# GpSimd adds a batch's seven flag blocks into one ahead of TensorE's counting and ranking products

**Profiler page.** One profiled execution on the slowest core, in us unless ns is written; L12 is line 12 of the kernel. 1 busy time (PEld: TensorE's weight loads), 2 busy tenths in 40 slices (PEclk: granted clock), 3 DMA queues, 4 the chain that ended last, 5 costly groups with the idle time before them and its releaser, 6 DMA issues. The chain is left out here.

```text
span 3716.3 us, 41623 instructions
## 1 busy us (share of the span) xinstructions
PE 2692.6 (72%) x10366; PEld 2022.3 (54%) x10366; DVE 2114.3 (57%) x4931; ACT 1237.4 (33%) x2686; POOL 2173.3 (58%) x2117
## 2 busy tenths in 40 slices
PE   5889987466666585775765757757768656599996
PEld 2777766244444353554554545535545444488885
DVE  7888987244444555556555465554555544766521
ACT  1111110243433342332433333334334332355542
POOL 0555555666666666666666666666666664356643
PEclk9666665688887887887877878878878777699998
DMA  3110130534443443453453334444443334566555
GB/s 106 33 34 28 34 96 6 104 99 99 97 100 94 101 100 95 99 111 101 100 109 99 96 94 100 110 98 104 106 103 93 99 98 143 178 163 138 112 96 115
DMA packets 418835, 361.73 MB, mean 97 GB/s; under 512 B 252024, under 2 KB 359936, under 8 KB 418368
## 3 DMA queue, kind: packets, MB, share of 16 engines
q0 software_dynamic: 106752, 246.86, 25.7%
q1 hardware_dynamic: 303376, 104.43, 12.5%
q10 hardware_dynamic: 8496, 8.09, 0.7%
HBM read 291.46 MB, written 67.59 MB: 97 GB/s over the span
## 5 line engine op out<-in xcount | busy, mean ns | idle before, releaser
L776 POOL DMA_INDIRECT rows<-support,t_dst x1624 | 1566.3, 964 | 907.9 <-issue 435.9
L946 PE MATMUL ps<-rows,hot 128*128 128x256 f32 x3248 | 995.2, 464 | 587.5 <-DVE R L1588 443.6
L1588 DVE TENSOR_TENSOR R<-R,ps 128x256 f32 x1624 | 683.5, 421 | 1098.2 <-issue 524.5
L946 PEld LDWEIGHTS ps<-rows,hot 128*128 128x128 f32 x3248 | 734.9, 235 | 839.3 <-issue 687.9
L1252 ACT ACTIVATE hot<-is_low,t_w 128x128 f32<-128x128 bf16 x1624 | 688.8, 512 | 280.6 <-remote 108.4
L750 POOL DMA_INDIRECT slots<-rec,st_pos x224 | 307.2, 1371 | 335.8 <-issue 151.3
L890 PE MATMUL ps<-spread,piece 128*104 128x64 bf16 x1568 | 302.3, 369 | 26.1 <-DVE spread L1488 26.1
L890 PEld LDWEIGHTS ps<-spread,piece 128*104 128x104 bf16 x1568 | 302.3, 286 | 32.3 <-DVE spread L1488 28.7
L819 POOL DMA_INDIRECT total<-y_w,zt x112 | 177.4, 1584 | 176.2 <-DVE y_w L1911 106.2
L1124 PE MATMUL ps<-zt_t,w_sel 128*128 128x256 f32 x896 | 206.8, 384 | 5.5 <-issue 3.4
L1136 PE MATMUL ps<-w_all,h_t 128*128 x896 | 205.7, 383 | 3.2 <-DVE y_w L1911 1.9
(11 more groups left out here) (268 smaller groups left out, 2935.7 us busy)
## 6 DMA issues: line engine op xcount, KB each, us to landing
rows<-support,t_dst POOLq DMA_INDIRECT x1624
zt<-routed SPq DMA_DIRECT2D x56, 268.0 KB
xa<-in_x SPq DMA_DIRECT2D x24, 512.0 KB
w_all<-in_L_ffn_W SPq DMA_DIRECT2D x16, 512.0 KB, 10.2
R<-zeros SPq DMA_DIRECT2D x1, 6400.0 KB, 27.2
out<-total SPq DMA_DIRECT2D x1, 6250.0 KB, 22.0
xin<-in_x SPq DMA_DIRECT2D x12, 512.0 KB
support<-sup_sb ACTq DMA_DIRECT2D x12, 512.0 KB
```

Of the source, the lines that this page charges most:

```text
L776: pool.indirect_dma_start(out=rows[h][:, j, :], out_offset=None, in_=support, in_offset=bass.IndirectOffsetOnAxis(ap=t_dst[a][:, col:col + ...
L946: last = pe.matmul(ps[q][:, t * D:(t + 1) * D], lhsT=hot[o][:, q * 2 + t, :], rhs=rows[h][:, q * 2 + t, :], start=True, stop=True)
L1588: dve.tensor_tensor(out=there, in0=there, in1=ps[q][:, t * D:(t + 1) * D], op=ALU.add).then_inc(carried, 1)
```

**Timings so far.**

- time, median of 3: 3712.44 us
- time of the profiled execution: 3718.06 us
- its span in the trace: 3716.3 us
- granted TensorE clock, mean: 0.789
- busy: PE, DVE, ACT, POOL: 2692.6, 2114.3, 1237.4, 2173.3 us
- 224 scatters of the sort (L750): first batch to last: slices 2 to 7 of 40

**Task.**

```python
def _L0_gnn_ref(x, edge_row, edge_col, edge_val, weight, bias):
    support = x @ weight
    msgs = edge_val[:, None] * support[edge_col]
    agg = jax.ops.segment_sum(msgs, edge_row, num_segments=N_NODES)
    return jax.nn.relu(agg + bias + x)
...
xn = _layernorm(x, axis=-1)
x = x + _L0_gnn_ref(xn, src, dst, edge_weight, ...) + _L0_mix_ref(xn[None], ...)[0]
x = x + _L0_ffn_ref(_layernorm(x, axis=-1)[None], ...)[0]
```

**Modification.** GpSimd gets a function that adds the seven flag blocks of a batch into one bf16 tile (two such tiles, used by turns), with six adds of 128 x 392 that wait for one another. TensorE's `ranks` waits for that sum and makes one product with the ones and one with the triangle. GpSimd adds the flags of batches 2i+2 and 2i+3 ahead of the scatters of batches 2i and 2i+1.

```diff
+SUM_SEQ = 2 * (JT - 2)
...
+        sums = [alloc(sorting, f"sums{k}", [P, NB * CH], BF16) for k in range(2)]
...
-            seq = Chain(pool, pool_seq)
+            seq = Chain(pool, pool_seq, pool_passed)
...
+            def add_flags(q, k, kept):
+                wait_apart(pool, oh_done, q + 1 if kept else q + (NQ + 1 - KEPT), pool_passed)
+                if not (isinstance(q, int) and q < 2):
+                    wait_apart(pool, oh_read, q + (NQ - 1), pool_passed)
+                one = [flagged(q, k, kept)[:, j, :, :].rearrange("p b c -> p (b c)") for j in range(JT)]
+                seq(pool.tensor_tensor(out=sums[k][:, :], in0=one[0], in1=one[1], op=ALU.add), apart=True)
+                for j in range(2, JT - 1):
+                    seq(pool.tensor_tensor(out=sums[k][:, :], in0=sums[k][:, :], in1=one[j], op=ALU.add), apart=True)
+                pool.tensor_tensor(out=sums[k][:, :], in0=sums[k][:, :], in1=one[JT - 1], op=ALU.add).then_inc(sums_done, 1)
+
             def pair(i, nb, nxt, kept):
-                for k in range(2):
-                    scatter(i * 2 + k, k)
-
-            over_sort(pool, None, 0, pair)
+                if nb or nxt:
+                    add_flags(i * 2 + 2, 0, kept == 2)
+                scatter(i * 2, 0)
+                if nb or nxt:
+                    add_flags(i * 2 + 3, 1, kept == 2)
+                scatter(i * 2 + 1, 1)
+
+            for q in range(2):
+                add_flags(q, q, True)
+            over_sort(pool, seq, SUM_SEQ, pair)
...
-            def ranks(q, k, kept):
-                if not kept:
-                    pe.wait_ge(oh_done, q + (NQ + 1 - KEPT))
+            def ranks(q, k):
+                pe.wait_ge(sums_done, q + 1)
                 if not (isinstance(q, int) and q == 0):
                     pe.wait_ge(t1v_done, q)
-                for j in range(JT):
-                    pe.matmul(ps[0][:, 0:NB * CH], lhsT=ones_bf[:, :], rhs=flat(q, k, j, kept), start=(j == 0), stop=(j == JT - 1))
-                for j in range(JT):
-                    last = pe.matmul(ps[1][:, 0:NB * CH], lhsT=tri_bf[:, :], rhs=flat(q, k, j, kept), start=(j == 0), stop=(j == JT - 1))
-                last.then_inc(oh_read, 1)
+                pe.matmul(ps[0][:, 0:NB * CH], lhsT=ones_bf[:, :], rhs=sums[k][:, :], start=True, stop=True)
+                pe.matmul(ps[1][:, 0:NB * CH], lhsT=tri_bf[:, :], rhs=sums[k][:, :], start=True, stop=True).then_inc(oh_read, 1)
```

More of the change, by code:

```diff
@@ L397, in program @@
         idx_done = sem("idx_done")
+        sums_done = sem("sums_done")
         t1v_done = sem("t1v_done")
@@ L912, in pair @@
             def pair(i, nb, nxt, kept):
-                ranks(i * 2 + 1, 1, kept >= 1)
+                ranks(i * 2 + 1, 1)
                 if nb > 1:
@@ L919, in pair @@
                 if nb or nxt:
-                    ranks(i * 2 + 2, 0, kept == 2)
+                    ranks(i * 2 + 2, 0)
                 if nxt:
@@ L925, in _ @@
             pe.wait_ge(mixw_in, 16 * MIXW_DMAS)
-            ranks(0, 0, True)
+            ranks(0, 0)
             turn(0, GB)
```

**Outcome.** The kernel now needs 2.9% more time.

The change made the kernel slower: 3823.67 us (median of 10 runs, 3810.74 to 3847.22) against 3722.03 us for the kernel before (median of 10 runs, 3699.75 to 3734.86); ratio 1.0287, 95% interval 1.0254 to 1.0319, so about 102 us. The profiled execution's span is 3813.6 us, 97 us above the one before.

What follows compares the result with a forecast made beforehand. VectorE was taken to pace the sort at about 20 us a batch. GpSimd's adds of 193 us exceed its 146 us of gaps by 47 us; the prediction took +43 us, so 3755 us, range 3695 to 3830.

Steps and rivals of the forecast that it cites:

- The main cause: In the sort, GpSimd becomes the longest engine; late scatters and sums hold up ScalarE, TensorE and VectorE; +43 us taken.
- the sum of the added work against GpSimd's gaps: In the sort, 168 GpSimd adds take 193 us against gaps of 146 us, so 47 us more than fits.
- the factor: GpSimd in the sort is slowed 1.4 times beside VectorE's long bf16 operations, raising the adds from about 138 to 193 us.
- The gaps: GpSimd's free time in the sort: 3.13 and 7.32 us a pair of batches, 146 us over 14 pairs.
- TensorE's saved time: Six of seven counting and ranking products removed in the sort, some 115 us of TensorE; at most 17.8 us come back.
- VectorE's own operations grew longer: In the sort, sharing with GpSimd may also lengthen VectorE's own operations; no size was given.

**Why the prediction was wrong in its size.**

The forecast was a slower kernel, 3755 us, 43 us above the time of before, in a range of 3695 to 3830 us. The kernel did become slower, but by 102 us, from 3722.03 to 3823.67 us, more than twice the forecast loss.

- **The main cause**, as forecast: GpSimd becomes the longest engine of the sort. A batch takes it eight scatters of 1.439 us with 0.36 us of issue before each, 14.4 us, and 8.75 us of adds, 23.1 us in all, where the kernel before did a batch in 20 us. In the 651.5 us from the first scatter to the last GpSimd waited only 38 us for other engines or for scatters to land; VectorE waited 54.2 us for scatters and TensorE 118.5 us for sums. Write-only instructions that held GpSimd about as long, with TensorE's seven products put back, gave the same sort: 654.2 us, against 651.5 with the change and 548.0 before.
- **The step that failed is the sum of the added work against GpSimd's gaps**: adds of 193 us less gaps of 146 us, 47 us too many. The mechanism held; all terms of the sum were off, and toward too small a loss. The adds were said to be 168 of 0.82 us (the time of an iota of as many elements), lengthened 1.4 times beside VectorE. They were busy 215.7 us, 1.284 us each, and with the waits between them held GpSimd 245 us. An add with VectorE out of the way took 0.92 to 0.94 us, not 0.82; 1.284 / 0.93 = 1.38, so the factor was near. The 0.18 to 0.26 us that each add waits for the one before it, because all six go through one tile, were left out.
- **The gaps took in less than was said, and the scatters grew.** Of the adds, those of three batches ran ahead of the first scatter; the others held GpSimd 210.8 us of the sort. GpSimd's time outside the scatters and the adds with their waits fell from 240.8 to 118.3 us, so the gaps took in 122.5 us, not 146. The scatters, put at no change, took 322.4 us in place of 307.2. 210.8 - 122.5 + 15.2 = 103.5 us, by which the sort grew. That all 245 us of adds less the 146 us also give 99 us is luck: these three errors nearly cancel. Whether the gaps would take in more with the adds behind a batch's scatters, and not ahead of them, was not tried.
- **TensorE's saved time brought nothing, where at most 17.8 us were to come back.** The counting and ranking products went from 127.0 to 28.9 us, 98 us less where some 115 were forecast. VectorE's waits for TensorE ahead of its selection tiles did go (2.7 us of idle time left, from 19.5), but VectorE waited 54.2 us for scatters instead. With the adds kept and TensorE's products put back, the sort took 653.4 us, the same as with the change. With half of the adds, where GpSimd isn't full, the waits went too, and the kernel stayed at 1.0023 of before, as VectorE's operations grew by about as much. What the saved time is worth with neither a full GpSimd nor longer operations of VectorE is not shown.
- **VectorE's own operations grew longer**, which the prediction named and put at nothing: 2200.7 us of busy time against 2114.3. In the trace a 2.30 us operation of VectorE that takes 1.58 us otherwise began 0.18 us after an add, and the next add, 2.05 us long, ran into it in turn. With four of the eight scatters left out this alone left 29 us of the loss; in the change it lies beside VectorE's waits. Ahead of the sort it shows: 14 flag operations took 2.20 us in place of 1.58 beside the first adds, and the first scatter came 6.8 us later, which the write-only instructions did not cause (101.2 us, against 102.3 before and 109.1 with the change). The Trainium skill's "SBUF — State Buffer", section "SBUF: two separate sides", calls the port pair that VectorE and GpSimd share an exclusive lock, which a VectorE operation with two SBUF inputs contends for only against a GpSimd operation that reads SBUF. The traces agree: beside adds the 128x392 product of two tiles took 903 ns in the mean, beside iotas, which read nothing, 362 ns, as before (363).
- **A fill that the kernel had absorbed now shows.** Some 10 us of the loss come at 588 us, when a 6400 KB fill starts and the scatters behind it land late: VectorE waits 15.1 us there for one of them, where before the longest such wait was 5.5 us. In the three other runs with a full or nearly full GpSimd a wait of 15.9 to 19.5 us ends 27 to 32 us after the fill starts, wherever that is; with half of the adds VectorE waits for scatters 4.6 us in all. So with its gaps gone GpSimd seems to have nothing left to catch up with. How much of it would go with the fill elsewhere was not tried.

**What to carry to other kernels.**

An engine that looks half idle (58% busy on the page) can have no more than 5 us of 20 to give in the stage that counts; read its gaps there, expect that they can't be filled to the last, and count with a chain of dependent instructions the wait between them, not just their durations. Once the added work exceeds the gaps, errors in its size come out as time: half of these adds cost nothing, all of them cost 102 us. Work taken off an engine that the pace-setter hardly waits for has little to give back: here the wait was 17.8 us, and none of it came back.

**What the runs showed of the hardware.**

- Dependent instructions of GpSimd on one tile start 0.16 to 0.26 us after one another: 0.18 for adds in the second half of the sort, 0.165 for iotas.
- A GpSimd iota of 128x392 bf16 that counts in steps of eight equal elements took 0.820 us among the constants at the start; one of as many elements with a running count took 0.457 us, in rows of eight and of fourteen. Which of the two differences, the pattern or the place, makes it is not shown; the number of elements alone is no safe price.
- TensorE's granted clock in the sort fell from 0.61 to 0.54 (405 to 450 us of each trace), so nearer to the lower of its two levels, 1.2 GHz (0.5), when the wide counting products went, and the 12 products of the graph layer's weights took 3.83 to 5.33 us instead of 2.75 to 3.27. With the adds kept and the wide products put back they took 2.75 to 3.32 us again, at 0.58 in that stretch. It was off the path, but it gives back part of what TensorE saved: the products of the weights took 80.9 us in place of 61.0. The stretch before and after, with each engine's busy time, PEclk and DMA share:

```profile
405.00:450.00 45.00, 41.05 (x193) 34.66 (x193) 41.53 (x73) 7.79 (x18) 26.66 (x20) 0.61 0.10 29
```

```profile
405.00:450.00 45.00, 31.49 (x139) 27.65 (x139) 42.73 (x64) 7.41 (x17) 35.21 (x29) 0.54 0.10 28
```
